# An expert stage whose accumulators are cleared without a transfer, and an attention loop in which PE forms the next scores earlier

### What is the reference?

```python
h = _L0_tok_ref(x, ...)                                  # embeddings, layer norm
# attention, H = 8, hd = 16, per sequence
scores = jnp.einsum('bhtd,bhsd->bhts', Q, K) / scale
attn = jax.nn.softmax(scores, axis=-1)
ctx = jnp.einsum('bhts,bhsd->bhtd', attn, V)
y = jnp.einsum('btd,ed->bte', ctx, W_o) + x              # then a layer norm
# experts: top 2 of 8 groups, in each the top 2 of 8 experts
v1, i1 = jax.lax.top_k(xt @ g1, 2)
v2, i2 = jax.lax.top_k(jnp.einsum('td,gde->tge', xt, g2), 2)
h1 = jax.nn.relu(jnp.einsum('td,gedh->tgeh', xt, W1) + b1)
y = jnp.einsum('tgeh,gehd->tged', h1, W2) + b2
out = sum over groups and experts of y * c1 * c2         # 4 experts per token
```

### What was edited?

In the attention the first half of `scores_for_max` of batch n+1 stands at the end of step n, after `context(n-1)` and before `context_out(n-2)`; the second half comes first in step n+1, before the output projection, which now treats batch n-3. DVE takes the first half of the maxima ahead of the residual. The pipeline has 23 steps and each routing moment comes one step sooner.

`y_blocks` is cleared by four memsets of DVE between the biases, no longer by a transfer. SyncE's pads wait only for the pads' own table. Ahead of its first tile PE makes 26 products of ones, once all but 5 of the dispatch's transfers are issued. The 128 tasks are straight code on PE, ScalarE and DVE where a loop of 16 was; they load 32 registers at each 32nd task where they loaded 16 at each 16th. SyncE keeps its loop.

```diff
-    LATEST = B + 8
-    MOMENTS_AT = (7, 11, 15, 19)
-    OUT_AFTER = 4
+    LATEST = B + 7
+    MOMENTS_AT = (6, 10, 14, 18)
+    OUT_AFTER = 3
...
+    TURN = 32
+    WARM, SPINS = 5, 26
...
-            sp.wait_ge(s("table_ready"), TABLES)
-            sp.dma_start(y_blocks[:], pad_rows[:, 0:D].unsqueeze(1).broadcast_to([P, NB + 1, D])
-                         ).then_inc(s("blocks_zero"), 16)
             for k in range(BY_SP):
                 sp.load(pad_regs, pad_at[0:1, k * PR:(k + 1) * PR])
                 for r in range(PR):
                     row = sp.snap(pad_regs[r], min_val=0, max_val=NE * REGION - P)
                     sp.dma_start(x_rows[bass.ds(row, P), :], pad_rows[:]).then_inc(
                         s("padded_first" if k < 2 else "padded_rest"), 16)
+            sp.wait_ge(s("table_ready"), TABLES)
...
+                        if c == RC - 1 and (ROUTED[c] - q) * PICKS - j == WARM:
+                            nc.gpsimd.memset(rows_done[:, 0:1], 0.0).then_inc(s("nearly_sent"), 1)
...
             def batch(n):
+                if n < B:
+                    scores_for_max(n, 1)
                 if 0 <= n - OUT_AFTER < B:
                     out_proj(n - OUT_AFTER)
-                if n < B:
-                    scores_for_max(n, 0)
-                    scores_for_max(n, 1)
...
                 if 0 <= n - 1 < B:
                     context(n - 1)
+                if n + 1 < B:
+                    scores_for_max(n + 1, 0)
                 if 0 <= n - 2 < B:
                     context_out(n - 2)
...
             pe.wait_ge(s("table_ready"), TABLES)
             pe.wait_ge(s("experts_in"), 16 * 2 * -(-(NE - LATE) // E))
             pe.wait_ge(s("bias_added"), NCH)
-            tile_in(0, 0)
-            tile_up(0, 0)
-            tile_in(0, 1)
-            tiles(0, False)
-            pe.wait_ge(s("experts_late"), 16 * LATES)
-            with pe.Fori(1, NT // RING - 1) as it:
-                tiles(it, False)
-            tiles(NT // RING - 1, True)
-
+            pe.load(regs, tab_e[0:1, 0:TURN])
+            pe.wait_ge(s("nearly_sent"), 1)
+            for i in range(SPINS):
+                nc.tensor.matmul(scores[:, 2, :], ones[:], ones[:].unsqueeze(1).broadcast_to([P, 4, P]), start=True,
+                                 stop=True)
+            task_in(0)
+            task_up(0)
+            task_in(1)
+            task_down(0)
+            task_in(2)
+            task_up(1)
+            for t in range(1, NT):
+                if t % TURN == 0:
+                    pe.load(regs, tab_e[0:1, t:t + TURN])
+                if t == RING:
+                    pe.wait_ge(s("experts_late"), 16 * LATES)
+                if t + 2 < NT:
+                    task_in(t + 2)
+                if t + 1 < NT:
+                    task_up(t + 1)
+                task_down(t)
...
             for c in range(NCH):
                 combT_copy(c)
-                k = BY_SP + c
-                if k * PR < NE:
-                    act.load(regs[0:PR], pad_at[0:1, k * PR:(k + 1) * PR])
+                if c < NCH - 1:
+                    lo = BY_SP * PR + c * PR
+                    act.load(regs[0:PR], pad_at[0:1, lo:lo + PR])
...
             def batch(n):
+                if n < B:
+                    maxima(n, 0)
                 if 0 <= n - OUT_AFTER < B:
                     residual(n - OUT_AFTER)
                 if n < B:
-                    maxima(n, 0)
                     maxima(n, 1)
...
             for c in range(NCH):
+                lo = c * (NB // NCH)
+                V.memset(y_blocks[:, lo:lo + NB // NCH + (c == NCH - 1), :], 0.0).then_inc(s("blocks_zero"), 1)
                 biases(c)
```

More of the change, by code:

```diff
@@ L388, in rows_in @@
                 sp.dma_start(x_t[:, r, :], x_rows[bass.ds(row, P), :]).then_inc(s(f"tile_loaded{r}"), 16)
-            sp.wait_ge(s("table_ready"), TABLES)
-            sp.dma_start(y_blocks[:], pad_rows[:, 0:D].unsqueeze(1).broadcast_to([P, NB + 1, D])
-                         ).then_inc(s("blocks_zero"), 16)
+            sp.wait_ge(s("table_ready"), 1)
             for k in range(BY_SP):
@@ L810, in _ @@
             queries_keys(0)
+            scores_for_max(0, 0)
             for n in range(LATEST):
@@ L841, in _, with task_in @@
                 biases(c)
[L844 to L851, removed]
+            def task_in(t):
+                pe.wait_ge(s(f"tile_loaded{t % RING}"), 16 * (t // RING + 1))
+                nc.tensor.transpose(x_bank[t % 2][:, 0:128], x_t[:, t % RING, 0:D], ident[:]).then_inc(s("xT_t_ps"), 1)
@@ L852, in tile_up, with task_up, task_down @@
+            def task_up(t):
+                pe.wait_ge(s("xT_t"), t + 1)
+                pe.wait_ge(s("w1_now"), t + 1)
+                w1 = w_now[:, t % W_BUFS, 0:FF].rearrange("d (p c) -> d c p", c=FC)
                 for k in range(FC):
-                    nc.tensor.matmul(h_bank[k][r % 2][:, 0:128], w1[:, k, :], xT_t[:, r % 2, :], start=True,
+                    nc.tensor.matmul(h_bank[k][t % 2][:, 0:128], w1[:, k, :], xT_t[:, t % 2, :], start=True,
                                      stop=True).then_inc(s(f"h_ps{k}"), 1)
-            def tile_down(it, r):
-                e = pe.snap(regs[r], min_val=0, max_val=NE - 1)
-                ge(pe, "y_summed", it * RING + r - 1)
+            def task_down(t):
+                e = pe.snap(regs[t % TURN], min_val=0, max_val=NE - 1)
+                ge(pe, "y_summed", t - 1)
@@ L860, in tile_down @@
                 w2 = experts[:, bass.ds(e, 1), FF + FC:EW].squeeze(1).rearrange("p (c d) -> p c d", c=FC)
                 for k in range(FC):
-                    pe.wait_ge(s(f"hT{k}"), it * RING + r + 1)
-                    ins = nc.tensor.matmul(y_bank[r % 2][:, 0:128], hT_t[:, r % 2, k, :], w2[:, k, :],
+                    pe.wait_ge(s(f"hT{k}"), t + 1)
+                    ins = nc.tensor.matmul(y_bank[t % 2][:, 0:128], hT_t[:, t % 2, k, :], w2[:, k, :],
                                            start=(k == 0), stop=(k == FC - 1))
@@ L865, in tile_down @@
                 ins.then_inc(s("y_ps"), 1)
[L867 to L887, removed]
+            regs = [pe.alloc_register(f"expert_p{r}") for r in range(TURN)]
@@ L1113, in _ @@
             act.wait_ge(s("table_ready"), 1)
-            regs = [act.alloc_register(f"expert{r}") for r in range(RING)]
+            regs = [act.alloc_register(f"expert{r}") for r in range(TURN)]
             for c in range(NCH):
                 combT_copy(c)
-                k = BY_SP + c
-                if k * PR < NE:
-                    act.load(regs[0:PR], pad_at[0:1, k * PR:(k + 1) * PR])
+                if c < NCH - 1:
+                    lo = BY_SP * PR + c * PR
+                    act.load(regs[0:PR], pad_at[0:1, lo:lo + PR])
                     for r in range(PR):
@@ L1131, in _ @@
             nc.scalar.copy(experts[:, NE - LATE:NE, FF:FF + FC], b1_late[:]).then_inc(s("b1_late_here"), 1)
[L1133 to L1140, removed]
-                               ).then_inc(s("w1_now"), 1)
@@ L1143, in relu @@
[L1143 to L1174, removed]
+            AHEAD = W_BUFS - 1
+            def w1_copy(t):
+                e = act.snap(regs[t % TURN], min_val=0, max_val=NE - 1)
+                ge(act, "hT0", t - W_BUFS + 1)
+                ge(act, "hT1", t - W_BUFS + 1)
+                nc.scalar.copy(w_now[:, t % W_BUFS, :], experts[:, bass.ds(e, 1), 0:FF + FC].squeeze(1)
+                               ).then_inc(s("w1_now"), 1)
@@ new lines, in relu @@
+            def relu(t):
+                act.wait_ge(s("w1_now"), t + 1)
+                act.wait_ge(s("h_ps0"), t + 1)
+                nc.scalar.activation(hT_t[:, t % 2, 0, :], h_bank[0][t % 2][:, 0:128], ACT.Relu,
+                                     bias=w_now[:, t % W_BUFS, FF:FF + 1]).then_inc(s("hT0"), 1)
+            act.load(regs, tab_e[0:1, 0:TURN])
+            for t in range(AHEAD):
+                w1_copy(t)
+            for t in range(NT):
+                relu(t)
+                if t + AHEAD == RING:
+                    act.wait_ge(s("experts_late"), 16 * LATES)
+                    act.wait_ge(s("b1_late_here"), 1)
+                if t + AHEAD < NT:
+                    if (t + AHEAD) % TURN == 0:
+                        act.load(regs, tab_e[0:1, t + AHEAD:t + AHEAD + TURN])
+                    w1_copy(t + AHEAD)
@@ L1577, in _ @@
             for c in range(NCH):
+                lo = c * (NB // NCH)
+                V.memset(y_blocks[:, lo:lo + NB // NCH + (c == NCH - 1), :], 0.0).then_inc(s("blocks_zero"), 1)
                 biases(c)
[L1580 to L1600, removed]
-                                       ALU.add).then_inc(s("y_summed"), 1)
@@ L1603, in ahead @@
[L1603 to L1607, removed]
-            regs = [dve.alloc_register(f"block{r}") for r in range(RING)]
-            def tiles(it, last):
-                lo = slice(it * RING, it * RING + RING) if isinstance(it, int) else bass.ds(it * RING, RING)
```

(55 more changed lines are left out.)

### Where does the old version spend its time?

The page is one execution under the profiler, slowest core; times in us unless marked ns, Lnnn a source line. Parts: engine busy times, 40 slices in busy tenths (PEclk is TensorE's granted clock), DMA queues, the critical chain, the costliest instruction groups (busy, mean ns, idle before and its releaser), DMA issues.

```text
span 384.2 us, 10475 instructions
## 1 busy us (share of the span) xinstructions
PE 269.6 (70%) x2472; PEld 226.1 (59%) x2473; DVE 254.7 (66%) x1008; ACT 169.0 (44%) x493; POOL 177.7 (46%) x322
## 2 busy tenths in 40 slices
PE   4978979999897332143320899989898999999600
PEld 1746656666665221022210798989898988989500
DVE  5765354799898968760000387878787878778546
ACT  1453654677485442000010265655565656556200
POOL 7024500203775777777000055535775756587400
PEclk9695999999898655555555599999999999999955
DMA  2799999800111111199997654333342433331096
GB/s 56 192 347 353 350 343 253 164 2 3 44 52 37 56 50 56 60 267 281 205 191 165 163 150 116 94 78 86 88 106 73 106 81 94 87 98 42 30 331 215
DMA packets 72683, 53.44 MB, mean 139 GB/s; under 512 B 7433, under 2 KB 68552, under 8 KB 72648
## 3 DMA queue, kind: packets, MB, share of 16 engines
q1 hardware_dynamic: 61722, 40.71, 40.6%
q0 software_dynamic: 4096, 8.53, 6.8%
q10 hardware_dynamic: 6830, 3.79, 4.6%
HBM read 30.46 MB, written 18.29 MB: 127 GB/s over the span
## 4 chain that ended last, share of the span: by engine, by line
PE 54%; DVE 20%; SPq 11%; issue 7%; DMA 3%; ACT 3%; POOL 1%; DVEq 0%; POOLq 0%; ACTq 0%
SPq L397 9%; PE scores L853 9%; PE routed L863 8%; PE context L863 7%; PE scores L846 4%; PE turned L853 4%; PE projected L853 4%; DVE h L1642 3%; PE scores L667 2%; DVE stage_area L1303 2%; PE scores L684 2%; DMA experts<-expert_outputs 1%; PE context L701 1%; SPq L394 1%; PE scores L687 1%
## 5 line engine op out<-in xcount | busy, mean ns | idle before, releaser
L1147 ACT ACTIVATE stage_area<-scores,stage_area 128x128 f32<-128x128 f32 x128 | 47.0, 367 | 71.4 <-PE scores L853 64.2
L516 POOL DMA_INDIRECT dispatched_rows<-experts,pick_row x64 | 63.5, 992 | 26.1 <-issue 18.6
L546 POOL DMA_INDIRECT expert_outputs<-stage_area,block_rows_i x64 | 64.0, 1001 | 18.6 <-POOL block_rows_i L544 17.5
L1140 ACT COPY stage_area<-experts 128x258 f32 x128 | 50.8, 399 | 8.6 <-DVE stage_area L1586 7.2
L853 PE MATMUL scores<-stage_area 128*128 128x128 f32 x256 | 54.0, 293 | 0.5 <-DVE stage_area L1582 0.5
L1582 DVE COPY stage_area<-scores 128x128 f32<-128x128 f32 x128 | 35.9, 281 | 25.3 <-PE scores L846 25.3
L846 PE MATMUL scores<-ident,stage_area 128*128 128x128 f32 x128 | 36.0, 281 | 22.0 <-DMA stage_area<-dispatched_rows 16.1
L541 POOL TENSOR_TENSOR rows_done<-block_rows,no_row 128x1 f32<-128x1 f32 x64 | 12.2, 191 | 70.1 <-DVE stage_area L1599 68.1
L853 PEld LDWEIGHTS scores<-stage_area 128*128 128x128 f32 x256 | 41.1, 201 | 2.8 <-DVE stage_area L1582 1.8
L863 PE MATMUL routed<-experts,stage_area 128*128 x256 | 40.3, 280 | 0.8
L863 PE MATMUL context<-experts,stage_area 128*128 x256 | 39.6, 277 | 0.0
(11 more groups left out here) (265 smaller groups left out, 570.6 us busy)
## 6 DMA issues: line engine op xcount, KB each, us to landing
experts<-in_L_ffn_W_dram SPq DMA_DIRECT2D x12, 1024.0 KB, 11.9
stage_area<-dispatched_rows SPq DMA_DIRECT2D x128, 66.0 KB
dispatched_rows<-pad_rows SPq DMA_DIRECT2D x4, 1056.0 KB, 14.3
stage_area<-pad_rows SPq DMA_DIRECT2D x1, 4160.0 KB, 23.4
experts<-expert_outputs SPq DMA_DIRECT2D x4, 1024.0 KB, 9.0
dispatched_rows<-pad_rows SPq DMA_DIRECT2D x41, 66.0 KB, 5.4
experts<-in_L_ffn_W_dram SPq DMA_DIRECT2D x2, 896.0 KB, 11.5
dispatched_rows<-pad_rows ACTq DMA_DIRECT2D x24, 66.0 KB
```

The source lines that it names most:

```text
L516: nc.gpsimd.indirect_dma_start(x_rows, bass.IndirectOffsetOnAxis(ap=pick_row[:, c % 2, q, j:j + 1], axis=0), payload[:, c % 2, q, j, :], N ...
L546: nc.gpsimd.indirect_dma_start(y_rows, bass.IndirectOffsetOnAxis(ap=block_rows_i[:, b:b + 1], axis=0), y_blocks[:, b, :], None).then_inc(s ...
L1140: nc.scalar.copy(w_now[:, r % W_BUFS, :], experts[:, bass.ds(e, 1), 0:FF + FC].squeeze(1)).then_inc(s("w1_now"), 1)
L1147: nc.scalar.activation(hT_t[:, r % 2, 0, :], h_bank[0][r % 2][:, 0:128], ACT.Relu, bias=w_now[:, r % W_BUFS, FF:FF + 1]).then_inc(s("hT0"), 1)
```

### How long did it take before?

| | us |
|---|---|
| time, median of 3 | 385.9 |
| the profiled execution's own time | 386.14 |
| its span | 384.2 |
| PE busy | 269.6 (70%) |
| DVE busy | 254.7 (66%) |
| ACT busy | 169.0 (44%) |
| POOL busy | 177.7 (46%) |
| mean granted clock of PE | 0.822 |

### Did it help?

Run time went down by 2.8%.

The changed kernel takes 375.6 us (median of 4 runs, 374.79 to 376.85), the kernel before 386.1 us beside it; the ratio is 0.972, 95% interval 0.968 to 0.976. That is 10.5 us gained where 31 us were forecast, outside the range of 346 to 364 us.

The account below looks back on a forecast made before the run. PE was taken as the limit from the first expert tile (212.41 us) until 361 us, the tail untouched. An earlier start (22 us), full clock (4 us) and fewer turns (5 us) sum to 31 us: 355 us, range 346 to 364 us.

Parts of the forecast that it names:

- the 4160 KB of zeros: SyncE ahead of the first tile: the zeros issued at 161.54 us delay its pads until 209.1 us, holding the first tile.
- the start of the tiles: Ahead of PE's first expert tile: tiles start near 190 us instead of 212.41 us, 22 us gained.
- a batch less and scores formed earlier bring everything 6 us forward: Attention: one batch less in the chain (4.95 us each) and earlier scores bring dispatch and tables some 6 us forward.
- The strongest way to the other side: DMA saturated again, turns costing 2 us more, batches stretched by a microsecond, only the earlier order left: about 391 us.
- The last bias at 181 us, the tiles near 190 us: Before the tiles: ScalarE's pad groups at about 7 us put the last bias near 181 us; 8 to 9 us warming follows.
- SyncE and the dispatch's landing both done near 178 to 181 us: Before the first tile: SyncE's pads and the dispatch's landing, brought some 6 us forward, are both done near 178 to 181 us.
- The clock gives back 4 us: Start of the tiles on PE: they run at full clock where the first 8 us passed at half, 4 us gained.
- Three turns instead of seven save 5 us: Register loads within the tiles: each turn loses about 1.8 us; three instead of seven save about 5 us.

### Why was the prediction wrong?

**The main cause of the outcome** was named rightly: the 4160 KB of zeros that SyncE transferred ahead of its pads are gone. With that transfer alone put back, and the pads behind it after the tables, the changed kernel took 393.3 us instead of 375.6 us; with the pads after the tables and no transfer it took 375.9 us. So the transfer itself costs 17.4 us here, in the profiles 13.6 us ahead of the first tile and 3.1 us within the tiles, where PE's clock was lower. The pads of SyncE took 42.80 us with it and 25.25 us without. The Trainium skill bears on this: "DMA: Bandwidth & Descriptors", section "Queues, rings and completion order", says that each of the two issuing sequencers has one row of rings, consumed in ring order. By that rule a pad waits behind the zeros; the trace agrees for SyncE, 15.50 us for one pad before. But the first eight pads of ScalarE, on a queue of its own, took 9.33 us with the transfer and 4.46 us without, so its traffic counts as well, and how much is the queue's is not shown.

Of the 31 us that were forecast, 22 us were to come by the start of the tiles and 9 us within them. The first tile came 12.3 us sooner and the tiles took 2.3 us more. So about half of what is missing lies on each side of the first tile.

**The step that failed first: a batch less and scores formed earlier bring everything 6 us forward.** The last placing came 5.6 us later, 158.80 instead of 153.22 us. With the attention's old order alone put back the kernel took 371.4 us, 4.2 us less, and the last placing came at 156.28 us. A step had been full of PE's work, 4.94 us with one wait of 0.35 us, so there was nothing for earlier scores to fill; the new order stretched an ordinary step to 5.90 us. Two costs make most of this up: two halves of the scores take 1.33 us apart where they take 0.97 us together, and PE waits two more times in a step, 0.23 us for ScalarE's exponentials and 0.26 us for DVE's residual. From the first batch to the sixteenth the new order took 8.4 us more, and the saved step gave 5.0 us back. The strongest way to the other side named just this stretch (a microsecond per batch), beside turns that cost 2 us and more, and the sum left the stretch out, though the step's rows showed that PE had no idle time to fill. The other 3.1 us of the 5.6 us lie between two kernels with the same attention order: 1.0 us of it is there at the first batch's products and 1.9 us by the fourth (50.55 and 52.48 us), where the kernel before had reached products of 0.50 us at 39.53 us and the other still had products of 0.81 us at 40.50 us. Five profiles with the new order differ by 2.8 us among themselves at the last placing, so these 3.1 us may be no more than such a difference; what makes it up stays open.

**The last bias at 181 us, the tiles near 190 us.** They came at 190.6 and 200.1 us. The tables were ready near 167 us, where 6 us ahead of the old 161.5 us had been forecast: that is 11 us. Behind them some terms were too large and some were missing, and they nearly cancel. The pads of SyncE took 26 us where 30 us were allowed, ScalarE's three groups 16.1 us where 21 us were, the warming 7.1 us where 8 to 9 us were. Not in the sum were the last bias's own products and addition behind the last group, 3.5 us (before, the last bias came at 197.0 us and not at 195 us), PE's first register load, 2.5 us between the last bias and the warming, and DVE's memset of 1.76 us, which stands in the chain ahead of the first bias.

**SyncE and the dispatch's landing both done near 178 to 181 us.** SyncE was done at 186.6 us. The dispatch was issued at 185.96 us and had landed at 193.5 us, 7.5 us behind its issue. This miss cost little, as the last bias and the warming ended later still; without the warming products it was what held the first tile, at 199.1 us.

**The clock gives back 4 us.** It gave 1.6 us in the tile stage against the same kernel without the warming products, which took 375.4 us in all, the same. Without them the low clock lasted 5.6 us of the tiles (199.1 to 204.7 us), where it had lasted 7.8 us before (212.4 to 220.2 us). The warming waits for the last bias, then runs 7.1 us, where without it the first rows were there at 199 us; it pays for itself and no more.

**Three turns instead of seven save 5 us.** They saved nothing: the tile stage grew by 2.3 us although its start was warm. Four turns fewer at the 1.8 us of before are 7.2 us, so the 5 us left some 2.5 us for a turn of 32 registers. It costs 5.05 us: ScalarE's, PE's and DVE's loads each stop the pipeline in turn. Three such turns are 15.2 us, seven of before about 12 us. And after the second of them the granted clock fell to 0.55 and 0.59 for 4 us, some 1.6 us more; three kernels with the same tile code did not have this fall. With loads of 16 registers the tiles took 146.7 instead of 150.4 us, 1.9 us a turn, and the clock stayed up.

The sum of what was seen: 17.9 us gained between the last placing and the first tile, 5.6 us lost ahead of it, 2.3 us lost in the tiles.

### What carries over to other kernels?

Before moving work forward within a software pipeline, look for idle time of the engine that limits the step: a step in which PE waits only 0.35 us of 4.94 had little to win, and grew from splitting a group of products and from placing one that another engine must read just before the next use of its bank. A bulk transfer of zeros ahead of small transfers on the critical path cost 17.4 us here, by its place in the queue, its traffic or both; let an engine with time to spare clear the buffer. Products that warm PE gained nothing here, as they stood in the way of the first tile for what they saved in the tiles; and where 4.86 us of idle time followed them, the clock of the first tiles was low all the same. Unrolling a loop doesn't remove the price of loading registers, and one large load in the middle of this pipeline of four engines cost more than twice one of half its size (5.05 against 1.9 us). And a difference of 1 to 2 us between single profiles can be one short fall of the clock: look at the granted clock before giving it to the edit.

### What did the runs show of the hardware that had not been expected?

Loads of registers from on-chip memory stalled the engines by more than in proportion: on DVE 0.76 us for 16 and 1.76 us for 32, on PE 0.24 to 0.52 and 1.37 us beyond the work that hid them. Why isn't shown.

Beside the pads the last indirect transfer of the dispatch landed some 7.5 us after the end of its issue in the changed kernel (185.96 to 193.50 us), and 8.53 us after it without the warming products, where the median of the 64 is 2.3 to 2.4 us; there the first read of rows behind it took 4.13 us. The zeros were gone in both, but the DMA share was 1.22 and 1.21 from 185 to 193 us. The transfers' lateness, not SyncE, is what holds the first rows now.

The granted clock fell to 0.55 and 0.59 for 4 us in the middle of the tiles, after two register loads in which PE was busy for 1.19 of 3 us. Four of the eight kernels profiled with this straight code had such a fall, always after the second of three turns and never after the first; the one with loads of 16 had none.

Straight code of 128 tasks on three engines took no measurable time of its own: a tile between turns took 1.03 us in both forms.
